# The first weights scaled apart, W_out summed on another engine, the last tile's first FFN blocks in column parts, and y turned in two parts

### Which function is being tuned?

```python
zxbcdt = u @ W_in.T                      # z: 1024 columns, x: 1024, B: 128, C: 128, dt: 16
xBC = silu(causal_conv4(xBC, conv_w) + conv_b)
dt = softplus(dt + dt_bias)
# per chunk of tokens: y = (C B^T * L * dt) x + exp(dA_cs) * (C S) + Dp * x;  S = decay * S + states
yg = y * silu(z)
yg = yg * rsqrt(mean(yg * yg) + EPS)
x1 = layernorm(u + (yg * norm_w) @ W_out.T)
# ternary_quant(w): s = mean(|w|); clip(round(w / s), -1, 1) * s
hidden = silu(x1 @ ternary_quant(W_up).T) * (x1 @ ternary_quant(W_gate).T)
out = layernorm(x1 + hidden @ ternary_quant(W_down).T)
```

### Which lines change?

Six things change. The scale of the B, C and dt columns of W_in is computed from them alone, and those columns are split before the x columns are summed (`xw` is the new step that holds the rest). The absolute sums of W_out go from eight ScalarE activations to two VectorE reductions. In the last tile the first four FFN blocks are done in parts of columns, some ahead of the last projection and some behind it. y is normalized, split, turned and awaited in two parts of 512 columns, in every chunk. The sort keeps the steps of one kind in their plan's order, and the tables of lags have other numbers. The counts of filler matmuls (`WARM`) before certain steps of the first tile change too. The lag tables are left out here; they are replaced whole.

```diff
-        y16 = zs2[:, :, :].rearrange("p s n -> p (s n)").bitcast(F16).rearrange("p (s i n) -> p s i n", s=2, i=2)
+        y16 = zs2[:, :, :].rearrange("p s n -> p (s n)").bitcast(F16).rearrange("p (s w i n) -> p s w i n", s=2, w=2, i=2)
...
-        abs_x, abs_z, abs_out = wsc[:, 40:41 + KD], wsc[:, 41 + KD:41 + 2 * KD], st[:, 1, 0, 0:XT]
-        tmp = [wsc[:, 10 + i:11 + i] for i in range(8)]
+        abs_x, abs_bc, abs_z = wsc[:, 40:40 + KD], wsc[:, 40 + KD:41 + KD], wsc[:, 41 + KD:41 + 2 * KD]
+        abs_out = st[:, 1, 0, 0:XT]
+        BC_INV = wsc[:, 39:40]
...
+        def comb_x(t):
+            return sc[:, t % 2, 5 + CT:6 + CT]
...
+        BC_PIECES = (0, 1, 6)
+
+        def of_piece(i):
+            return tmp[8] if i in BC_PIECES else tmp[0]
...
+        PARTS = [(0, 2 * P), (2 * P, 3 * P), (3 * P, T)], [(0, 3 * P), (3 * P, T)]
+
+        def columns(t, e):
+            return [(0, T)] if t < NT - 1 or e >= 4 else PARTS[e // 2]
...
+            if not ahead:
+                plan += [("up_part", t, 0, 0), ("up_part", t, 1, 0)]
             plan.append(("project", t, NC - 1))
             spare(early, 2)
             plan += [("x1_norm", t, NC - 1), ("turn_x1", t, NC - 1)]
+            if not ahead:
+                plan += [("up_part", t, 0, 1), ("up_part", t, 1, 1), ("up_part", t, 2, 0), ("up_part", t, 3, 0)]
...
-        PLAN = [("setup",)] + inw[:3]
+        PLAN = [("setup",)] + inw[:2] + [("xw",)] + inw[2:3]
...
-        LENGTH = dict(xp=2.6, tr=0.5, dt_first=0.9, cs=0.9, dec=0.2, up=3.45, down=3.45, ffn_last=3.45, gate=2.6, cb=0.2, decay=1.75,
+        LENGTH = dict(xp=2.6, tr=0.5, dt_first=0.9, cs=0.9, dec=0.2, up=3.45, up_part=1.75, down=3.45, ffn_last=3.45, gate=2.6, cb=0.2, decay=1.75,
                       y_state=1.75, new_state=1.75, y_chunk=1.75, project=5.2)
...
-        WARM = {'wsum': 3, 'tr': 0, 'y_state': 0, 'new_state': 0, 'y_chunk': 7, 'turn_y': 7, 'turn_x1': 10}
-        START, LATER = ("ffw", "inw", "outw"), ("up", "up_end", "down", "ffn_last", "ffn_store")
+        WARM = {'wsum': 0, 'tr': 0, 'y_state': 0, 'new_state': 4, 'y_chunk': 9, 'turn_y': 9, 'turn_x1': 11}
+        START, LATER = ("ffw", "inw", "outw", "xw"), ("up", "up_part", "up_end", "down", "ffn_last", "ffn_store")
         due, clock = [], 0.0
         for step in PLAN:
             for part in parts(*step[1:]) if step[0] == "mix" else [step]:
-                due.append((clock, part))
+                due.append((clock if step[0] != "setup" else -100.0, part))
...
+                if start and len(step) > 1:
+                    one = f"{what}_{step[min(2, len(step) - 1)]}"
+                    time += LAG0["ALL"].get(one, 0.0) + LAG0[engine].get(one, 0.0)
                 return time + lag["ALL"].get(what, 0.0) + lag[engine].get(what, 0.0)
-            return [step for _, step in sorted(due, key=key) if does is None or step[0] in does]
+            top, keyed = {}, []
+            for entry in due:
+                step = entry[1]
+                kind = name(*step) if step[0] in START else step[0]
+                top[kind] = max(top.get(kind, -1e9), key(entry))
+                keyed.append((top[kind], step))
+            return [step for _, step in sorted(keyed, key=lambda e: e[0]) if does is None or step[0] in does]
...
-                hold(psF if last else psM, "po", k)
-            elif what == "up":
-                hold(psF, "up", *a)
-                hold(psF, "gt", *a)
+                hold(psF if last and a[0] + 1 < NT else psM, "po", k)
+            elif what == "up" and len(columns(*a)) == 1 or what == "up_part" and a[2] == 0:
+                ring = psM if len(columns(*a[:2])) == 2 else psF
+                hold(ring, "up", *a[:2])
+                hold(ring, "gt", *a[:2])
...
-                pe.wait_ge(sem["yT_in"], 16 * (k + 1))
                 bank = take("po", k)
                 for x in range(XT):
+                    pe.wait_ge(sem[f"yT_in{x // XB}"], 16 * (k + 1))
                     for yi, wi in ((0, 0), (0, 1), (1, 0)):
-                        i = mm(bank[:, :], yT[:, yi * XT + x, :], Wout[:, wi, x, :],
+                        i = mm(bank[:, :], yT[:, (x // XB * 2 + yi) * XB + x % XB, :], Wout[:, wi, x, :],
                                start=(x == 0 and yi == wi), stop=(x == XT - 1 and yi == 1))
                 i.then_inc(sem["po_full"], 1)
 
-            def up(t, e):
+            def up_part(t, e, j):
+
+                a, b = columns(t, e)[j]
                 pe.wait_ge(sem["ffn_ready"], 1)
-                pe.wait_ge(sem["x1T_in"], 16 * NC * (t + 1))
+                pe.wait_ge(sem["x1T_in"], 16 * (NC * t + b // P))
                 for kind, Wm, full in (("up", Wup, "up_full"), ("gt", Wgate, "gate_full")):
-                    bank = take(kind, t, e)
+                    bank = bank_of[kind, t, e] if j else take(kind, t, e)
                     for kd in range(KD):
                         for i in range(2):
-                            ins = mm(bank[:, :], Wm[:, kd, e * P:(e + 1) * P], x1T[:, i, kd, :],
+                            ins = mm(bank[:, a:b], Wm[:, kd, e * P:(e + 1) * P], x1T[:, i, kd, a:b],
                                      start=(kd == 0 and i == 0), stop=(kd == KD - 1 and i == 1))
-                    ins.then_inc(sem[full], 1)
+                    if b == T:
+                        ins.then_inc(sem[full], 1)
+
+            def up(t, e):
+                up_part(t, e, len(columns(t, e)) - 1)
...
-                    ve.wait_ge(sem["x_scale"], 1)
+                    ve.wait_ge(sem["bc_scale"], 1)
                     ve.wait_ge(sem["small_done"], 2)
-                    then(v.tensor_scalar(comb, uall, IN_INV, 1.0 / U_TOP, ALU.mult, ALU.mult))
-                    v.tensor_scalar(w_last, cw[:, :, HALO], comb, None, ALU.mult).then_inc(sem["u_comb"], 1)
+                    then(v.tensor_scalar(comb, uall, BC_INV, 1.0 / U_TOP, ALU.mult, ALU.mult))
+                    v.tensor_scalar(w_last[:, XT:], cw[:, XT:, HALO], comb, None, ALU.mult).then_inc(sem["u_comb"], 1)
+                    if t:
+                        u_scale_x(t)
+
+            def u_scale_x(t):
+                umax, uall, su, comb, half, w_last = tile_scalars(t)
+                ve.wait_ge(sem["x_scale"], 1)
+                then(v.tensor_scalar(comb_x(t), uall, IN_INV, 1.0 / U_TOP, ALU.mult, ALU.mult))
+                v.tensor_scalar(w_last[:, :XT], cw[:, :XT, HALO], comb_x(t), None, ALU.mult).then_inc(sem["u_comb"], 1)
...
-                ve.wait_ge(sem["abs_x"], KD + 1)
-                sum_scale(abs_x, W_TOP, IN_INV, 0, sum_of["x"], "x_scale")
+                ve.wait_ge(sem["abs_bc"], 1)
+                sum_scale(abs_bc, W_TOP, BC_INV, 8, sum_of["bc"], "bc_scale")
                 u_split(0)
+
+            def xw():
...
+                ve.wait_ge(sem["abs_x"], KD)
+                sum_scale(abs_x, W_TOP, IN_INV, 0, sum_of["x"], "x_scale")
+                u_scale_x(0)
...
+                if i < 2:
+                    ve.wait_ge(sem["small_in"], 16 * 6)
+                    ve.wait_ge(sem[f"wout_in{i}"], 16)
+                    then(v.tensor_reduce(abs_out[:, XH * i:XH * i + XH], stageO[i], AX.X, ALU.add, apply_absolute_value=True))
+                    v.tensor_tensor(abs_out[:, XH * i:XH * i + XH], abs_out[:, XH * i:XH * i + XH],
+                                    nw[:, XH * i:XH * i + XH], ALU.mult).then_inc(sem["abs_out"], 1)
...
-                hi, lo = (y16[:, c % 2, i, :] for i in range(2))
-                ve.wait_ge(sem["y_hi"], k + 1)
-                v.scalar_tensor_tensor(lo, y, st[:, t % 2, c, 1:2], hi, ALU.mult, ALU.subtract).then_inc(sem["y_lo"], 1)
+                for w, cols in enumerate(halves):
+                    hi, lo = (y16[:, c % 2, w, i, :] for i in range(2))
+                    ve.wait_ge(sem["y_hi"], 2 * k + w + 1)
+                    v.scalar_tensor_tensor(lo, y[:, cols], st[:, t % 2, c, 1:2], hi, ALU.mult,
+                                           ALU.subtract).then_inc(sem["y_lo"], 1)
...
-                    accum_out=abs_x[:, KD:KD + 1]).then_inc(sem["abs_x"], 1)
+                    accum_out=abs_bc).then_inc(sem["abs_bc"], 1)
+                u_split(0)
+
+            def xw():
                 for kd in range(KD):
...
-                    se.wait_ge(sem["x_scale"], 1)
-                    win_hi(*in_pieces[i], tmp[0])
+                    se.wait_ge(sem["bc_scale" if i in BC_PIECES else "x_scale"], 1)
+                    win_hi(*in_pieces[i], of_piece(i))
...
-                if i < 2:
-                    for x in range(XH * i, XH * i + XH):
-                        se.wait_ge(sem["small_in"], 16 * 6)
-                        se.wait_ge(sem[f"wout_in{i}"], 16)
-                        se.wait_ge(sem["abs_z"], KD)
-                        se.wait_ge(sem["abs_out"], x - 1)
-                        act(junk[:, x % 2 * D:x % 2 * D + D], stageO[i][:, x % XH, :], ACT.Abs, scale=nw[:, x:x + 1],
```

(80 more changed lines are left out.)

53 lines of the change are left out of this document (21 added, 32 removed).

### Where does the old version spend its time?

How to read it: one execution, slowest core, us unless ns; L and a number is a source line. 1 busy time by engine, 2 the same in 40 slices (tenths; PEclk the granted TensorE clock), 3 DMA queues, 4 the chain that set the end, 5 groups by cost and what they waited for, 6 DMA issues and landing times.

```text
span 1661.6 us, 21336 instructions
## 1 busy us (share of the span) xinstructions
PE 1546.8 (93%) x7912; PEld 799.6 (48%) x7912; DVE 1182.3 (71%) x2019; ACT 702.6 (42%) x1095; POOL 392.2 (24%) x415
## 2 busy tenths in 40 slices
PE   4658999999999999999999999999999999999798
PEld 2335544455545545455444554445444554445343
DVE  5868786678758687577867787586875878666445
ACT  5876553334523453324533355234533345333222
POOL 1014300253003600154002530045100540035201
PEclk9869899999999999999999999999999999999899
DMA  7124300022101220012100221012200120002200
GB/s 267 64 102 133 65 19 15 2 56 51 33 14 26 52 64 1 14 45 58 39 14 7 58 45 32 15 26 51 64 1 14 45 58 14 15 13 58 45 1 26
DMA packets 126983, 71.59 MB, mean 43 GB/s; under 512 B 108960, under 2 KB 109472, under 8 KB 125856
## 3 DMA queue, kind: packets, MB, share of 16 engines
q1 hardware_dynamic: 126880, 70.23, 16.4%
HBM read 36.26 MB, written 8.39 MB: 27 GB/s over the span
## 4 chain that ended last, share of the span: by engine, by line
PE 78%; DVE 13%; ACT 5%; issue 3%; DMA 1%; POOL 0%; SPq 0%; DVEq 0%; ACTq 0%; POOLq 0%
PE psF L719 25%; PE psM L563 17%; PE psF L728 11%; PE psM L708 7%; PE psM L697 6%; PE psF L708 3%; PE psM L687 2%; PE psM L676 2%; DVE work L940 2%; PE psM L616 2%; PE psF L665 1%; DVE work L1054 1%; DVE sc L776 1%; DVE work L1009 1%; DVE work L955 1%
## 5 line engine op out<-in xcount | busy, mean ns | idle before, releaser
L719 PE MATMUL psF<-x1T,Wup 128*128 128x512 f16 x1024 | 243.6, 381 | 8.5 <-DMA x1T<-x 8.5
L719 PE MATMUL psF<-x1T,Wgate 128*128 128x512 f16 x1024 | 242.9, 380 | 0.0
L563 PE MATMUL psM<-uTs,Win 128*128 128x512 f16 x960 | 218.9, 384 | 14.6 <-DVE Win L831 7.3
L728 PE MATMUL psF<-Wdown,hid 128*128 128x512 fp8e4 x1024 | 228.9, 379 | 0.4 <-DVE hid L1096 0.4
L563 PE MATMUL psM<-Win,uTs 128*128 128x512 f16 (+1 forms) x1152 | 191.0, 313 | 10.4 <-ACT xtok L1248 10.4
L1396 POOL TENSOR_TENSOR work<-xtok,dts 128x1024 f32<-128x1024 f32 x28 | 53.3, 1903 | 602.1 <-ACT xtok L1248 602.1
L1096 DVE TENSOR_TENSOR hid<-work,hid 128x512 f16<-128x512 f32 x128 | 98.0, 766 | 133.5 <-ACT hid L1323 133.5
L940 DVE SCALAR_TENSOR_TENSOR work<-work,cw 128x512 f32<-128x512 f32 x240 | 179.8, 749 | 6.0 <-issue 0.2
L1332 ACT ACTIVATE work<-psF,wsc 128x512 f32<-128x512 f32 x128 | 88.0, 688 | 220.9 <-PE psF L719 212.7
L719 PEld LDWEIGHTS psF<-x1T,Wgate 128*128 128x128 fp8e4 x1024 | 99.9, 98 | 122.5 <-DVE work L1086 2.5
L719 PEld LDWEIGHTS psF<-x1T,Wup 128*128 128x128 fp8e4 x1024 | 100.2, 98 | 119.6 <-DMA x1T<-x 9.0
(11 more groups left out here) (193 smaller groups left out, 2205.2 us busy)
## 6 DMA issues: line engine op xcount, KB each, us to landing
uTf<-in_uT SPq DMA_DIRECT2D x8, 1024.0 KB, 5.6
res<-in_u SPq DMA_DIRECT2D x32, 256.0 KB, 3.0
out_y<-x SPq DMA_DIRECT2D x32, 256.0 KB, 2.1
hid<-in_W_inT SPq DMA_DIRECT2D x4, 512.0 KB, 8.5
work<-in_W_inT SPq DMA_DIRECT2D x1, 2048.0 KB, 9.3
hid<-in_W_upT SPq DMA_DIRECT2D x2, 1024.0 KB, 5.8
hid<-in_W_gateT SPq DMA_DIRECT2D x2, 1024.0 KB, 5.2
hid<-in_W_downT SPq DMA_DIRECT2D x2, 1024.0 KB, 7.7
```

The source lines that it names most:

```text
L563: i = mm(bank, w if channels_out else x, x if channels_out else w, start=(kd == 0 and wi == ui), stop=(kd == KD - 1 and wi == 1))
L719: ins = mm(bank[:, :], Wm[:, kd, e * P:(e + 1) * P], x1T[:, i, kd, :], start=(kd == 0 and i == 0), stop=(kd == KD - 1 and i == 1))
L728: ins = mm(bank[:, :], hid[:, i, n, c * P:(c + 1) * P], Wdown[:, h * EH + n, :], start=(n == 0 and i == 0), stop=(n == EH - 1 and i == 1))
```

### What were the times without the change?

| | |
|---|---|
| median of 3 runs | 1661.1 us (1660.21 to 1665.31) |
| the profiled execution | 1662.94 us, span 1661.6 us, mean granted clock 0.981 |
| PE busy | 1546.8 us, 93% of the span |
| VectorE (DVE) busy | 1182.3 us, 71% |
| ScalarE (ACT) busy | 702.6 us, 42% |
| PE busy in 0 to 208 us, the sum of seven stretches | 139.1 us |
| PE busy in 200 us of the middle (600 to 800 us) | 195.59 us |
| eight matmuls of 512 columns of an FFN block (W_up), pipelined, at 1575.24 us | 1.89 us |
| PE, the waits of all 8 tiles: for DVE's FFN results before the decay matmuls (L665) | 23.0 us in 21 waits |
| an ACT activation of 128x512 out of PSUM (L1288) | 602 ns |
| a VectorE maximum over 128x2048 (L776) | 2.29 us |

### Faster or slower?

Change in run time: -1.1%.

The kernel after took 1643.15 us (median of 4 runs, 1642.32 to 1643.94), the kernel before 1660.65 us in the same session (median of 4, 1658.32 to 1665.31). The ratio is 0.9891, 95% interval 0.9869 to 0.9913: faster by 1.1%. The profiled executions span 1661.6 and 1641.0 us, 20.6 us apart.

A forecast was written before the change was run, and what follows sets the result against it. TensorE was taken as the bound in the middle (busy 195.59 of 200 us), so gain was expected chiefly at the ends: 10.5 (start) + 8.5 (end) + 3 (middle) = 22 us, giving 1639 us, range 1625 to 1651 us.

The forecast's parts named there:

- The start: Kernel start up to 104.86 us: B, C and dt split earlier, ScalarE relieved of W_out sums; 10.5 us gain.
- The first step: Start: with their own scale B, C and dt columns split some 5.5 us earlier, convolutions behind them starting that much sooner.
- The second step: 75 to 100 us: eight W_out activations off ScalarE free 6.4 us, two reductions go to VectorE; 5 us counted.
- The end: Last tile: FFN column parts fill TensorE's waits of 2.39 and 8.48 us and keep the clock up; 8.5 us gain.
- The middle: Middle of the kernel: the new order may shorten the small waits; 3 us gain.
- The step that failed: Each chunk: splitting y adds short ACT and DVE instructions and a second transfer; no cost entered in the sum.
- The rival that the prediction named: Two queued transposes land y later; 31 projections each wait 1 us: loss of 9, 1670 us; chance of slower 0.03.

### Why was the prediction right, and by which errors?

The forecast was 1639 us, from 22 us of gain: 10.5 at the start, 8.5 at the end, 3 in the middle. Measured were 1643.15 us and 17.5 us (20.6 between the profiled spans). The direction and the size were right; the reasons were right for about half of it, and that the errors nearly cancelled was luck.

**What made the kernel faster.** No single part did; two parts together gave most of it, the new order of the steps and the column parts of the last tile's FFN blocks. The order, put alone into the kernel before, brought 7.8 us (1655.99 against 1663.8 us, ratio 0.9953, 0.9933 to 0.9973), and its last y matmuls came 10.3 us sooner. The column parts brought 7.6 us (without them 1650.72 us), by filling the time in which TensorE had waited 8.48 us for the last x1. The W_out sums on VectorE brought 3.1 us (back on ScalarE 1646.21 us), the own scale of B, C and dt 1.6 (with one scale for all 1644.72 us). Against them the two halves of y cost 7.4 us: with y whole the kernel took 1635.73 us, the fastest of all that were run. Up to the last chunk's y matmuls the traces give: order 10.3, small preparations behind the first split 3.1, W_out sums 4.1, own scale 1.75, less 6.6 for the halves, makes 12.65, where 12.95 was measured. The 3.1 was not run alone; it is the y matmuls' start in tile 0 with the order alone, 116.52 us, less that with one scale, 109.15, less the 4.23 of the W_out sums. The 6.6 hold 0.6 that the two traces were already apart before any y was split.

**The start, 10.5 us forecast.** The first step said that B, C and dt could be split 5.5 us earlier and that everything behind would start that much sooner. The first projection did start 7.2 us sooner. But only 4.2 of that is the scale's: 3 us is VectorE's small preparations (the longest a copy of 1.22 us) having moved behind the first split of W_in, which the prediction did not see. And a head start is not a gain: of the 4.2 us, 1.6 were left 80 us later, since x still waits for its own sums. So this term was 1.75 us instead of 5.5. The second step, ScalarE relieved of the W_out sums in the stretch where TensorE waits for it, was right: 5 us forecast, 4.1 to 4.2 by the traces, 3.1 by the medians.

**The end, 8.5 us forecast, 7.6 measured.** The prediction let parts of the FFN blocks fill the waits for the last y and the last x1, and the mechanism was right. The wait for x1 fell from 8.48 to 1.50 us and the one for y from 2.39 to nothing, and the first FFN matmuls are no longer slow. What was left out is that VectorE has four finished blocks to work off when the parts end. Its 2.1 us of work per block was in the timeline; with ScalarE's turn in between it finished one every 2.8 us. TensorE then waits 2.66 us for a bank, and eight matmuls behind that wait took 3.33 us instead of 1.89, so 4.1 us go back. In the trace with y whole the eight matmuls behind the same wait took 1.90 us, so the clock did not fall there.

**The middle, 3 us forecast.** The new order was to shorten small waits, and did: it took away TensorE's wait for VectorE's dt step, 0.65 us in each of six tiles (3.9 us). From tile 1 to the last chunk the lead with the order alone grew by 4.4 us.

**What the sum left out.** The order's work in tile 0: run alone in the kernel before, it was 5.9 us ahead in tile 1. Of that, 4.5 us is TensorE's clock: before, it had waited 1.82 us, and then 32 y matmuls took 6.93 us instead of 3.68 and 24 of the projection 6.59 instead of 5.34, at a mean granted clock of 0.68 between 184 and 200 us. In the new order it had waited 0.84 us, with 18 instead of 14 filler matmul passes, and the clock stayed at 1.00. Which of the two kept it there was not tried. Of the two levels, 1.2 and 2.4 GHz, TensorE had the lower one for a good part of the first stretch and the upper one throughout the second. The Trainium skill, in "TensorE: Matmul & The Clock Gate", section "What's actually happening", says that a gate passes half or all of the clock's pulses by how busy the engine has lately been; the trace agrees, with almost twice the time for the same matmuls.

**The step that failed.** "Splitting y adds a short ACT and a short DVE instruction to each chunk and a second transfer", taken as free; it cost 7.4 us. The instruction is short only alone, 0.75 us for a half. Its two inputs are in SBUF, and in 24 of the 32 chunks a GpSimd instruction ran beside it. Whole, it took 1.28 us alone and mostly 1.73 us beside GpSimd; in 13 chunks both halves were caught by a GpSimd instruction and took 3.94 us together. The prediction could not read this from the kernel before: there GpSimd ran beside only 10 of the 32 splits, and it was the new order that made it 24. In the middle, up to 2 us more on VectorE cost little. In tile 0, where VectorE also rounds the FFN weights, the halves cost some 3.5 us, and in the last tile 1.8. With GpSimd made to wait for the split, all 64 halves took 0.75 us, and the kernel 1638.84 us. This shows that GpSimd stretches them. It does not show that the stretching makes up the 7.4 us, since that run gained nothing in tile 0 and won its time by a shorter wait in the middle tiles; how much of the loss is stretching, and how much the second ScalarE instruction and transfer, is open. The Trainium skill, in "SBUF — State Buffer", section "SBUF: two separate sides", says that VectorE and GpSimd share a pair of ports under a lock which one instruction holds to its end, and that a VectorE instruction with two SBUF inputs is blocked while GpSimd has it. The trace agrees: in one chunk the two halves end at 726.39 and 728.69 us, the GpSimd instructions beside them at 725.84 and 728.15, and all 37 stretched halves end 0.55 us after a GpSimd instruction. The rival that the prediction named, transposes landing later and 31 projections waiting, did not occur: in the kernel after no projection waited for y.

So 22 us was near the truth because the own scale was set 4 us too high and the loss of the halves (7 us) was missing, while the order in tile 0 (6 us) and the moved preparations (3 us) were missing too. That every part adds up with the others as it does alone was not shown; 0.3 us of the 12.95 is unexplained by that sum, and single traces differ by more.

### What carries over to other kernels?

Before an elementwise VectorE instruction is cut in two, look at what GpSimd does at that moment: each piece can wait for a GpSimd instruction to end, so the wait is paid once per instruction, not per element. A new order of steps moves that neighbour too: read it in a trace with the new order. A head start in a stage counts only by what is left of it at the next point where TensorE waits for somebody else. A gap of TensorE is best filled with parts of work that comes anyway, but count how the engine that empties the banks will catch up.

### What did the runs show of the hardware that was not expected?

A VectorE instruction on half the elements (128x512) took as long beside GpSimd as the whole one (128x1024) did: mostly 1.63 or 2.38 us, against 1.73 or 2.34. Alone they took 0.75 and 1.28 us. The halves of the kernel after, with shortest, median and longest in ns:

```profile
L1129 DVE SCALAR_TENSOR_TENSOR work<-work,st x64: 737/1626/2385, 117.9 to 1537.0; 128x512 f16<-128x512 f32 x64
```

A VectorE multiply-and-add of one SBUF tensor with scalars (128x2048) went from 1.32 us to 3.00 us in the run in which GpSimd waited for the split of y: a GpSimd instruction that began with it took 1.91 us, and VectorE's ended 1.08 us after that one. So two tensor inputs are not needed for it.

After a wait of 2.2 to 2.4 us TensorE's clock sometimes falls and sometimes does not, in the same place of different tiles. These rows are both of the kernel after, in two tiles, each behind a wait of 2.35 us and one short matmul:

```profile
1096.78 2.75 PE L609 MATMUL psM<-Win,uTs 128*128 128x512 f16 x12
...
1287.24 4.17 PE L609 MATMUL psM<-Win,uTs 128*128 128x512 f16 x12
```

The mean granted clock from 1286 to 1292 us was 0.72. Seven traces, all but that of the run in which GpSimd waited for the split of y, have such waits in front of the decay matmuls in six tiles each (2.2 to 2.35 us), and the matmuls behind 12 of these 42 were slow. Such steps make the offset between two traces jump by 1.5 to 2 us. In the eighth trace the waits that take their place are at most 1.5 us, and no matmuls behind them were slow.

A transposing DMA of half the data took 3.2 us from issue to landing (median of 64) where the whole took 4.3 (median of 32).
